# GroupNorm, shift and blur: tables inside the first load, an identity made on chip, tile 0's statistics on ScalarE

**Profile.** The page is one execution under the profiler, slowest core; times in us unless marked ns, Lnnn a source line. Parts: engine busy times, 40 slices in busy tenths (PEclk is TensorE's granted clock), DMA queues, the critical chain, the costliest instruction groups (busy, mean ns, idle before and its releaser), DMA issues.

```text
span 153.1 us, 1014 instructions; the slowest of 8 cores (151.1 to 153.1 us)
## 1 busy us (share of the span) xinstructions
PE 49.7 (32%) x296; PEld 31.4 (20%) x296; DVE 118.8 (78%) x202; ACT 80.1 (52%) x72; POOL 0.2 (0%) x4
## 2 busy tenths in 40 slices
PE   0000000210022421429999913899940510000000
PEld 0000000210021421424444413555520510000000
DVE  2006899995999849999999898999999769998000
ACT  3001300006999999949999699949950334400000
POOL 0000000000000000000000000000000000000000
PEclk9999999999999999999999995569996555555555
DMA  4999999999999999999999997869999799999993
GB/s 134 261 279 318 344 338 334 332 351 338 355 351 342 334 338 347 364 334 338 330 411 402 342 342 293 342 240 434 342 338 347 291 411 342 342 338 351 349 347 135
DMA packets 3755, 50.54 MB, mean 330 GB/s; under 512 B 545, under 2 KB 674, under 8 KB 674
## 3 DMA queue, kind: packets, MB, share of 16 engines
q1 hardware_dynamic: 3456, 50.33, 93.6%
q10 hardware_dynamic: 290, 0.10, 0.3%
HBM read 25.27 MB, written 25.17 MB: 329 GB/s over the span
## 4 chain that ended last, share of the span: by engine, by line
DVE 56%; PE 12%; issue 9%; DMA 7%; ACT 7%; DVEq 0%; ACTq 0%
DVE tiles L728 16%; DVE pieces L618 12%; DVE tiles L724 9%; DMA work<-plan_row 7%; DVE work L703 6%; DVE work L709 5%; PE rowblur_ps L379 4%; PE rowblur_ps L383 4%; PE rowblur_ps L381 4%; ACT work L478 3%; DVE rowblur_ps L709 1%; ACT tiles L478 1%; DVE mask L603 1%; DVE mean_var L625 1%; ACT unread L441 1%
## 5 line engine op out<-in xcount | busy, mean ns | idle before, releaser
L448 ACT ACTIVATE unread<-tiles,nmean_i 128x4096 fp8e4<-128x4096 f32 x7 | 25.9, 3707 | 0.2
L441 ACT ACTIVATE unread<-tiles 128x4096 fp8e4<-128x4096 f32 x7 | 25.2, 3604 | 0.1
L618 DVE BATCH_NORM_STATS2 pieces<-tiles 128x6 f32<-128x512 f32 x40 | 24.5, 678 | 0.0
L341 PE MATMUL nmean_ps<-nmean_i,mask 128*64 128x1 f32 x112 | 8.4, 222 | 49.1 <-DVE m_i L630 31.5
L728 DVE SCALAR_TENSOR_TENSOR tiles<-work,ratio,tiles 128x1568 f32<-128x1568 f32 (+11 forms) x18 | 20.5, 1137 | 0.6
L341 PEld LDWEIGHTS nmean_ps<-nmean_i,mask 128*64 128x64 f32 x112 | 8.0, 180 | 49.9 <-DVE m_i L630 31.6
L728 DVE SCALAR_TENSOR_TENSOR tiles<-rowblur_ps,ratio,tiles 128x1472 f32<-128x1472 f32 (+7 forms) x10 | 17.4, 1749 | 0.1
L341 PE MATMUL var_ps<-var_i,mask 128*64 128x1 f32 x112 | 8.6, 244 | 26.1 <-DVE var_i L650 19.0
L454 ACT ACTIVATE std<-var_ps,tapsum_eps,tapsum 128x1 f32<-128x1 f32 x12 | 4.1, 341 | 24.6 <-PE var_ps L341 24.6
L478 ACT ACTIVATE work<-tiles,shift,scale 128x1024 f32<-128x1024 f32 (+4 forms) x15 | 16.6, 1125 | 0.4
L379 PE MATMUL rowblur_ps<-work,diagonal 128*128 128x512 f32 (+1 forms) x24 | 13.8, 660 | 1.5 <-DVE tiles L728 1.5
(11 more groups left out here) (44 smaller groups left out, 34.8 us busy)
## 6 DMA issues: line engine op xcount, KB each, us to landing
tiles<-x SPq DMA_DIRECT2D x12, 2048.0 KB, 36.6
out<-tiles SPq DMA_DIRECT2D x12, 2048.0 KB, 11.2
diagonal<-identity ACTq DMA_DIRECT2D x1, 64.0 KB, 17.5
table<-tables ACTq DMA_DIRECT2D x1, 36.0 KB
work<-plan_row ACTq DMA_DIRECT2D x1, 0.6 KB
```

Of the source, the lines that this page charges most:

```text
L341: last = nc.tensor.matmul(to[HALF * h:HALF * (h + 1)], mask[:, sh, MASKS.index(groups), :], src[:, st:st + 1], start=(n == 0), stop=(n == ...
L441: nc.scalar.activation(unread[:], tiles[:, slot(t), :], ACT.Identity, scale=-1.0 / HW, accum_out=nmean_i[:, t:t + 1], saturate=False).then ...
L448: nc.scalar.activation(unread[:], tiles[:, slot(t), :], ACT.Square, bias=nmean_i[:, t:t + 1], accum_out=m2_i[:, t:t + 1], saturate=False). ...
L618: nc.vector.bn_stats(pieces[:, i, :], pieces_of(t)[:, i, :]).then_inc(pieces_done, 1)
```

**Old kernel.**

| | before |
|---|---|
| time, median of 3 (lowest to highest) | 154.71 us (154.67 to 154.85) |
| the profiled execution: its time, span of its slowest core | 154.96 us, 153.1 us |
| busy: DVE, ACT, PE | 118.8 us (78%), 80.1 us (52%), 49.7 us (32%) |
| DMA queue of the loads and stores | 50.33 MB, 93.6% of 16 engines' span |
| issue of a load to its landing, min / median / max | 10.6 / 36.6 / 60.9 us |
| wait of VectorE's first table step, until | 10.3 us, 12.16 us |
| issue of the last store | 141.28 us |

**Task.**

```python
# x: (32, 384, 64, 64) f32; offset: (48, 2) f32, about multiples of 16 plus a fraction
g = x.reshape(B, 32, 12, H, W)                       # GroupNorm over 12 channels, eps 1e-5
n = ((g - mean(g, (2, 3, 4))) / sqrt(var(g, (2, 3, 4)) + eps)).reshape(x.shape)
off_round = round(offset)                            # one integer shift for each 8 channels
out = displace(n, off_round)                         # moved by it, zeros where nothing is
frac = offset - off_round
kern = exp(-((fx + frac_x)**2 + (fy + frac_y)**2) / 0.5); kern /= sum(kern)   # 3x3, separable
return x + depthwise_conv3x3(out, kern, padding=1)
```

**Modification.** The tables (offsets, signs, batch of each row) are put in front of tile 0's data in each of its rows in HBM, with 8 more columns that tell the row's channel, and one load brings all. The separate loads of the tables and of the identity matrix go; the identity is made by VectorE as the product of the batch and channel columns. ScalarE takes tile 0's mean and square passes right after its two Exp, and VectorE's order is changed around it: zero edges and diagonals come before the first statistics, spread(0) before tile 2's first half, finish(0) before its second, spread(1) before tile 5's statistics, and tile 9's statistics stand as a whole behind blur(4). ScalarE's root(1) and root(2) stand between a mean pass and its square pass.

```diff
@@ -41,6 +41,7 @@
 FAR = 1000.0
 PIECE = 512
 ROW_PITCH = HW + 256
+TABLE = 4 * TILES + 3 * BATCHES + CH
 SCRATCH = 256
 SLOTS = 12
 
@@ -59,7 +60,7 @@
 TENSOR_ROWS = [2, 5]
 VECTOR_ROWS = [t for t in STORE_ORDER if t not in TENSOR_ROWS]
 
-VECTOR_STATS = [0, 1, 2, 5, 9]
+VECTOR_STATS = [1, 2, 5, 9]
 SCALAR_STATS = [t for t in range(TILES) if t not in VECTOR_STATS]
 
 ROUNDS = [[3], [7], [5], [6], [1, 0], [2, 4]]
@@ -116,7 +117,7 @@
 assert set(STORE_ORDER[:2]) == {0, 1} <= set(EARLY_TILES)
 
 
-def norm_shift_blur(nc, x, tables, plan_row, identity, out):
+def norm_shift_blur(nc, x, plan_row, out):
     f32, i32, f8 = mybir.dt.float32, mybir.dt.int32, mybir.dt.float8e4
     ALU = mybir.AluOpType
     ACT = mybir.ActivationFunctionType
@@ -135,7 +136,7 @@
 
         return NORMED_AT[t] + normed_size(t) - 1
 
-    LAST_SLOT = (TILES - 1) * HW
+    LAST_SLOT = TABLE + (TILES - 1) * HW
     NORMED_AT = {t: 0 for t in (0, 4, 3, 8, 11)}
     NORMED_AT[7] = behind(3)
     BLURRED_AT = max(normed_size(t) for t in (0, 4))
@@ -166,7 +167,6 @@
 
         tiles_room = sb("tiles", [P, LAST_SLOT + WIDE_SIZE])
         work = sb("work", [P, WORK])
-        table = sb("table", [P, 2 * PAIRS + 3 * BATCHES])
         whole = sb("whole", [P, PAIRS])
         frac = sb("frac", [P, PAIRS])
         ratio = sb("ratio", [P, 2, PAIRS])
@@ -214,7 +214,7 @@
         normed_done = sem("normed_done")
         near_tap = sem("near_tap")
         rows_done = sem("rows_done")
-        diagonals_in = sem("diagonals_in")
+        identity_made = sem("identity_made")
         diagonals_done = sem("diagonals_done")
         tensor_rows = sem("tensor_rows")
         last_slot_free = sem("last_slot_free")
@@ -224,11 +224,13 @@
         wide_cleared = sem("wide_cleared")
 
 
-        tiles = tiles_room[:, 0:TILES * HW].rearrange("p (n e) -> p n e", e=HW)
+        table = tiles_room[:, 0:TABLE]
+        tiles = tiles_room[:, TABLE:TABLE + TILES * HW].rearrange("p (n e) -> p n e", e=HW)
         moves = work[:, MOVES_AT:MOVES_AT + BITS * 3 * PAIRS].rearrange("p (i m n) -> p i m n", i=BITS, m=3)
         row = work[0:1, 0:6 * PAIRS].rearrange("p (k n) -> p k n", k=3)
         offs, signs = table[:, 0:PAIRS], table[:, PAIRS:2 * PAIRS]
-        batch_of = table[:, 2 * PAIRS:].rearrange("p (s b) -> p s b", s=3)
+        batch_of = table[:, 2 * PAIRS:TABLE - CH].rearrange("p (s b) -> p s b", s=3)
+        channel_of = table[:, TABLE - CH:TABLE]
         FRAC_READY, FLAG_READY, TAPS_READY = 6, 13, 17
 
         SPREAD_STEPS = 4
@@ -268,7 +270,7 @@
 
         def wide_flat(t, a):
 
-            room, at = (work, 0) if a == 0 else (tiles_room, 0 if t in LAST_TILES else LAST_SLOT)
+            room, at = (work, 0) if a == 0 else (tiles_room, TABLE if t in LAST_TILES else LAST_SLOT)
             return room[:, at:at + WIDE_SIZE]
 
         def wide(t, a, start=1):
@@ -316,7 +318,11 @@
                 if t == TILES - 1:
 
                     sp.wait_ge(last_slot_free, 1)
-                sp.dma_start(tiles[:, slot(t), :], x[t][:, 0:HW]).then_inc(loaded[t], 16)
+                if t == 0:
+
+                    sp.dma_start(tiles_room[:, 0:TABLE + HW], x[0][:, 0:TABLE + HW]).then_inc(loaded[0], 16)
+                else:
+                    sp.dma_start(tiles[:, slot(t), :], x[t][:, 0:HW]).then_inc(loaded[t], 16)
 
             def store(t):
 
@@ -425,9 +431,7 @@
         @block.scalar
         def _(act):
 
-            act.dma_start(table[:], tables).then_inc(table_in, 16)
-            act.dma_start(row, plan_row).then_inc(table_in, 16)
-            act.dma_start(diagonal[:, 0], identity).then_inc(diagonals_in, 16)
+            act.dma_start(row, plan_row).then_inc(plan_in, 16)
             act.wait_ge(ready, FRAC_READY)
             nc.scalar.activation(ratio[:, 0], frac[:], ACT.Exp, bias=minus2[:, 0:1], scale=4.0).then_inc(exps_done, 1)
             nc.scalar.activation(ratio[:, 1], frac[:], ACT.Exp, bias=minus2[:, 0:1], scale=-4.0).then_inc(exps_done, 1)
@@ -447,6 +451,9 @@
                 act.wait_ge(means_done, n + 1)
                 nc.scalar.activation(unread[:], tiles[:, slot(t), :], ACT.Square, bias=nmean_i[:, t:t + 1],
                                      accum_out=m2_i[:, t:t + 1], saturate=False).then_inc(squares_done, 1)
+
+            mean_pass(0)
+            square_pass(0)
 
             def root(t):
 
@@ -493,12 +500,12 @@
                 mean_pass(3)
                 square_pass(3)
                 mean_pass(4)
+                root(1)
                 square_pass(4)
-                root(1)
                 normalise(1)
                 mean_pass(6)
+                root(2)
                 square_pass(6)
-                root(2)
                 normalise(2, 0)
                 normalise(2, 1)
                 root(4)
@@ -527,7 +534,7 @@
                     normalise(t)
 
             def run_off_plan():
-                for t in SCALAR_STATS[:-1]:
+                for t in SCALAR_STATS[1:-1]:
                     mean_pass(t)
                     square_pass(t)
                 for t in EARLY_TILES:
@@ -561,10 +568,12 @@
 
             step(nc.vector.memset(minus2[:], -2.0))
             nc.vector.memset(mask[:], 0.0).then_inc(masks_done, 1)
+            nc.vector.memset(diagonal[:, 0], 0.0).then_inc(identity_made, 1)
             nc.vector.memset(nmean_ps[:, 0:TILES], 0.0).then_inc(masks_done, 1)
 
 
-            dve.wait_ge(table_in, 2 * 16)
+            dve.wait_ge(plan_in, 16)
+            dve.wait_ge(loaded[0], 16)
             step(nc.vector.tensor_tensor(frac[:], offs, signs, ALU.mult))
             step(nc.vector.tensor_scalar(frac[:], frac[:], FAR, -FAR, ALU.min, ALU.max))
             step(nc.vector.tensor_scalar(whole[:], frac[:], ROUND, None, ALU.add))
@@ -590,6 +599,15 @@
             step(nc.vector.tensor_tensor(tapsum2[:], tapsum[:, :, 0], tapsum[:, :, 0], ALU.mult))
             step(nc.vector.tensor_scalar(tapsum2_eps[:], tapsum2[:], EPS, None, ALU.mult))
             assert steps_done[0] == TAPS_READY
+
+
+            dve.wait_ge(identity_made, 1)
+            for h in range(2):
+                rows = slice(HALF * h, HALF * (h + 1))
+                to = diagonal[rows, 0, rows].rearrange("p (b c) -> p b c", c=CH)
+                nc.vector.tensor_tensor(to, batch_of[rows, 0, :].unsqueeze(2).broadcast_to([HALF, BATCHES, CH]),
+                                        channel_of[rows, :].unsqueeze(1).broadcast_to([HALF, BATCHES, CH]),
+                                        ALU.mult).then_inc(identity_made, 1)
 
 
             dve.wait_ge(masks_done, 1)
@@ -667,7 +685,7 @@
             def make_diagonals(t):
 
                 if t == TENSOR_ROWS[0]:
-                    dve.wait_ge(diagonals_in, 16)
+                    dve.wait_ge(identity_made, 3)
                 else:
 
                     wait_rows(dve, TENSOR_ROWS[0])
@@ -754,26 +772,24 @@
                         do(what)
 
             def run_on_plan():
-                tile_stats(0)
-                tile_stats(1)
-                tile_stats(2, [0])
-                spread(0)
-                tile_stats(2, [1])
-                finish(0)
                 zero_edge(0)
                 zero_edge(1)
                 zero_edge(2)
                 make_diagonals(2)
+                tile_stats(1)
+                spread(0)
+                tile_stats(2, [0])
+                finish(0)
+                tile_stats(2, [1])
                 blur(0, {2: [(zero_edge, 4)]})
+                spread(1)
                 tile_stats(5, [0])
-                spread(1)
+                finish(1)
                 tile_stats(5, [1])
-                finish(1)
                 blur(1, {0: [(spread, 2)], 1: [(free_last_slot, 1)], 2: [(finish, 2)], 3: [(spread, 3)]})
                 finish(4)
-                tile_stats(9, [0])
                 blur(4)
-                tile_stats(9, [1])
+                tile_stats(9)
                 blur(2, {2: [(finish, 5), (zero_edge, 5), (zero_edge, 3), (zero_edge, 7), (make_diagonals, 5)],
                          3: [(spread, 4)], 4: [(finish, 3)]})
                 blur(3, {0: [(finish, 7)], 1: [(zero_edge, 8)]})
@@ -923,17 +939,20 @@
     batch_of = (np.arange(P) % HALF // CH)[:, None] == np.arange(BATCHES)
     middle_groups = (CH * (UNIT // 2) + ch)[:, None] // GROUP
     batch_of = np.concatenate([batch_of, batch_of & (middle_groups == 0), batch_of & (middle_groups == 1)], 1)
+    channel_of = ch[:, None] == np.arange(CH)
 
     arrays = []
     for core in range(CORES):
         half = core % HALVES
         mine = own(x, core)
-        laid = np.zeros((TILES, 2, BATCHES, CH, ROW_PITCH), x.dtype)
+        laid = np.zeros((TILES, P, ROW_PITCH), x.dtype)
         offs = np.empty((2, TILES, 2), offset.dtype)
         signs = np.empty((2, TILES, 2), np.float32)
         plan = np.empty((2, TILES, 2), np.float32)
         for p, (t, h) in PLACE.items():
```

(12 more changed lines are left out.)

**Forecast.** Full DMA engines and, where stores wait, nearly always busy VectorE were taken as the bounds. About 3.6 us left at tile 2, matched to the DMA hole, was taken as 3.3 us at the end: 151.4 us, range 150.0 to 153.4.

**Effect.** Change in run time: -0.26%.

| | before | after |
|---|---|---|
| time, median of 14 runs each on one chip (lowest to highest) | 154.70 us (154.33 to 155.04) | 154.23 us (153.83 to 154.87) |
| ratio, 95% interval | 1 | 0.9974 [0.9963, 0.9985] |
| the profiled execution: its time, span of its slowest core | 154.96, 153.1 us | 154.75, 153.0 us |
| VectorE busy / ScalarE busy | 118.8 / 80.1 us | 114.1 / 87.4 us |
| VectorE's last instruction ends | 141.26 us | 136.02 us |

The account below looks back on a forecast made before the run.

Parts of the forecast that it names:

- The steps on VectorE: VectorE up to tile 2: 5.4 us of statistics removed, less new work and waits, leaving about 3.6 us.
- a wait for TensorE: VectorE waits about 1.3 us for TensorE's first group means, which tile 2's pieces used to cover.
- the wait in front of blur(4): Before blur(4), the first half of tile 9's statistics no longer fills VectorE's wait, costing about 2.2 us.
- a TensorE wait of 0.7 us: A VectorE wait for TensorE before tile 2 is ready, expected to vanish, gaining 0.7 us.
- the hole in the DMA share: Between 90 and 110 us stores wait for VectorE, share 0.81 and 0.87; earlier stores would close 1.9 and 1.3 us.
- The other side: Slower case: tile 0 and its tables land late, say at 18 us, later steps slip, about 156.2 us; slower chance 0.07.

Follow-up runs that it names:

- the statistics alone: The kernel before with only tile 0's statistics on ScalarE and the changed orders, tables and identity by their own loads; ratio 1.0009 [0.9983, 1.0035].
- the tables alone: The changed kernel with tile 0's statistics on VectorE and the old orders; tables with tile 0, identity made on chip; ratio 1.0002 [0.9980, 1.0024].

**Why the prediction was wrong.**

It forecast 151.4 us, 3.3 us below 154.71; the kernel takes 154.23 us. Faster was right, the size was wrong by a factor of seven and the time lies outside the range.

**The main cause: the end is set by the transfers to and from HBM, whose rate is shared among the cores, and VectorE's 5.2 us became almost all slack.** With all computation taken out and only the 24 transfers left, the kernel took 0.9906 of the time before (interval 0.9869 to 0.9943): some 1.5 us, by the interval 2.0 at most, is all that any earlier store could bring, and 3.3 us was out of reach. The same transfers with the four odd cores quiet took 0.824 of it, at 430 GB/s for each core instead of 337 to 367, at the same DMA share of 1.0.

The Trainium skill, HBM Reference, section Specifications (TRN2), states that two NeuronCores share a stack's bandwidth, about 358 GB/s for each with both streaming and about 425 for one alone. The 349 GB/s of the changed kernel and the 430 GB/s here are near it; between 80 and 90 us, with all eight at work, the changed kernel's slowest core moved 374, more than the page's figure. That it is the HBM stack and not another shared path was not told apart by a run.

**The steps on VectorE had the right mechanism, and their sum was too small.** The tables come with tile 0 no later than before: first step at 11.46 us, 12.16 before. ScalarE's two passes fit where it was idle: they run from 12.96 to 20.5 us. The removal of tile 0's statistics (5.4 us) is first cut by a wait for TensorE (forecast 1.3 us, measured 1.42) and later by the wait in front of blur(4) (forecast 2.2, measured 2.06). The forecast was that blur(0) and blur(1) start some 5 us sooner and that, with a TensorE wait of 0.7 us gone, 3.6 us are left when tile 2 is ready. Measured: 5.5 us, 6.1 us, and 5.2 us at tile 2's last piece; its column taps started 3.95 us sooner, and two waits of 0.73 and 0.36 us vanished behind that, of which the forecast had counted the first. The rest of VectorE's order kept these 5.2 us to the end (136.02 us, 141.26 before). So VectorE gave 1.6 us more than was forecast, and the kernel 2.8 us less.

**The step that failed turned the hole in the DMA share into time.** The prediction added the missing shares (0.81 and 0.87 in two stretches of 10 us, 3.2 us in all) and took them for transfer time that an earlier VectorE would win. Three things are wrong in that:

- A share is busy time and not bytes. In the hole the engines moved 391 GB/s for a full share, and after the change, with the share at 1.00, 349; a 16 KB row took 0.686 us there before and 0.755 us after. In the first of the two stretches 23% more busy time moved 10% more bytes. Priced in bytes, the hole is an estimate of 1.4 us: 317 and 332 GB/s before, 349 and 350 after, 0.50 MB in 20 us, at 349 GB/s.
- The slowest core's hole is not the chip's. In the mean of eight cores the same two stretches moved 327 and 343 GB/s before and 348 and 349 after, an estimate of 0.8 us, and at 120 to 130 us the kernel before moved more, 367 against 340. By 140 us 0.65 us is left of it.
- A mean over 16 engines doesn't say which of them were idle. The transfers' last parts landed at 97.3, 104.0, 110.2, 116.2, 121.5 us before and at 97.7, 103.8, 109.9, 115.8, 121.8 us after, so what the kernel waits for had hardly moved. Mostly the engines ahead stood idle: on five cores one engine at least was always at work, on the other three none was for 0.8 to 1.1 us. The ones ahead now finish the last store at 148.6 us instead of 150.5, while the last part comes at 151.4 instead of 151.9. The idle time went from the middle to the tail, where the share over the last 13 us is now 0.71 on the slowest core (0.82 before) and 0.69 in the mean of eight (0.76).

Over the whole kernel the transfers' busy share rose from 93.6% to 96.0% of the span for the same 50 MB. The Trainium skill, Perfetto Trace Analysis, section Identifying the Most-Contended Engine, says to judge DMA by its use of HBM's bandwidth, since the occupancy of 16 engines misleads. The trace agrees: over the span the kernel before moved 329 GB/s, the changed one 329, and the bare transfers 330, so there was next to nothing to win.

**The other side was bounded by a delay.** When VectorE of the changed kernel was delayed by about 7.9 us in front of tile 2, the time rose by 1.3% (2.0 us), from 1.001 to 1.014 of the kernel before, or by 1.7% (2.6 us) if the changed kernel is taken at its 0.9974; 2.4 us of delay cost 0.2 to 0.5% (0.3 to 0.8 us) by the same two measures. The changed kernel and the delayed ones were timed in different calls, which is why both are given. So lateness of VectorE is paid at a quarter to a third of its size here. The forecast had priced it near 1 for 1. It isn't even, though: the last 4.05 us, beyond where VectorE ended in the kernel before, cost 2.2 us, about half.

**What stays open.** The 0.4 us itself was measured on one chip (ratio 0.9974, 0.9963 to 0.9985); in a call on another chip the changed kernel stood at 1.001 (0.9979 to 1.0040), and its cores' spans, averaged over all executions compared, at 154.08 us beside 153.92 before. Neither the statistics alone (1.0009 ± 0.0026) nor the tables alone (1.0002 ± 0.0022) shows it. Nor is it shown why the changed kernel, at a full share from 90 us on, is still 1.0% above the bare transfers: the spread of the 16 parts grows to about 4.4 us in it and stays at 3.6 us in the bare ones, and its transfers follow one another every 6.02 us instead of 5.91 (from the twelfth load's landing to the last store's, midway between first and last part: 80.1 to 152.3 and 79.9 to 150.8 us, by 12). What slows them wasn't tried.

**What to carry to other kernels.**

Before pricing a hole in the DMA share, divide the rate by the share in the hole and outside it. If the rate for a full share rises in the hole, bandwidth is the limit and not the engines' time, and filling the hole returns less than its area: price it in bytes, over all cores. Where a kernel moves nearly its whole time at a constant GB/s, take the bare transfers as the floor, and cap the forecast by it. Bytes by that rate are too blunt for a few us: here 50.4 MB at 349 GB/s is 144 us, and with the 8.8 us until the first part lands 153 us, an estimate on either side of the forecast. A run with nothing but the loads and stores measures the floor. An engine with a 78% busy share and the longest chain can still be nearly off the path: here 5.2 us of it bought 0.4 us, since the queue behind it had a transfer waiting nearly all the time.

**What the runs showed of the hardware.**

- A core's 16 DMA engines moved 430 GB/s with the odd cores quiet and 337 to 367 GB/s (stretches of 20 us) with all eight streaming, and in both cases their share read 1.0: the same 16 KB row takes longer, 0.61 us on average with the odd cores quiet (cores 0 and 2) and 0.75 us with all eight at work, from 40 to 100 us.
- With all eight cores at work the 16 parts of one 2 MB transfer drift apart while the queue doesn't run dry, to 4.0 us for tile 5's store in the changed kernel (mean of eight cores), and come together again, to 0.8 us, where it does. With the odd cores quiet they stayed 0.9 to 1.0 us apart from the second transfer to the last on cores 0 and 2, with the share at 1.0; on cores 4 and 6 they jumped apart once, to 7.2 and 3.4 us.
